# Earlier slots for a batch's input projection and attention input in a turn-ordered mixer and attention kernel

## The chip, the cores and the metric

The kernel runs on one core of one Trainium2 chip. The time is the device time of that core in microseconds (us) for one execution; the result is the median of the runs. Engines are named as in the profile: PE (matrix products; PEld its weight loads), DVE, ACT, POOL, and SP, which here only issues DMA transfers.

## What is computed

A batch is 512 tokens of 256 channels; there are eight. Each goes through a gated convolution mixer, through attention with 16 heads of width 16, and through four experts. Cut to what the change touches:

```python
# mixer, x of one batch normalised twice before
xi, z = split(xn @ in_w.T + in_b)          # 2 x 512 channels
xc = silu(causal_conv4(xi) + conv_b)
gate = sigmoid(mean((xc @ xproj_w.T)[..., C part]))
y = (xc * gate + D * xc) * silu(z)
x1 = x + norm(y @ out_w.T + out_b + residual)
# attention on a normalised x1
h = rms(norm(x1), n1_w)
q, k = rms(heads(h @ wq.T), qn_w), rms(heads(h @ wk.T), kn_w)
v = heads(h @ wv.T)
ao = softmax(causal(q @ k.T / 4)) @ v @ wo.T
# then experts(x + ao), a last norm and a residual
```

## The kernel before

There are two stages. `experts` comes second and is not touched. The first, `mixer_attention_experts`, runs in **turns**. In a turn, four batches are under way at once (the arguments of `turn`): `mix` is in the mixer, `qkv` (the batch before it, also called `nxt`) gets its queries, keys and values, `att` is in attention, and `tail` gets its output projection. Turn 0 and turn 1 have no `att`, turns 8 to 10 have no `mix`. Turns 3 to 6 are one loop; the others are written out. `tail` exists from turn 3 on.

A turn has 8 pairs of heads times 5 units, that is 40 **slots** (0 to 39). All engines go through the slots in order, and each engine runs its instructions in program order. In every slot PE does `scores` of the pair under way (L979, L980), which ACT turns into exponentials (L566), and `scores_for_max` for the pair two further on (L963, L964), whose row maxima DVE takes (`maxima`, L771 or L767). Each of the two has two banks, so `scores_for_max` of a slot needs DVE's maxima of two slots before. From slot 30 on, `scores_for_max` works on pair 0 of the next batch.

Everything else has its slot in a table. FRONT holds the products of the mixer and of the attention input: `zt` (transposed mixer input), `in` (input projection, eight products of six matmuls), `ht` (transposed attention input), `gate`, `qk` (query and key products of four token tiles), `v`, `qt` (transposed chunks of q and k), `out` (output projection; each entry takes its own slot and the next). ODD holds the value sums (`pv`), the output transposes (`ot`, `ot-`) and the tail. Single numbers say when an engine does a step: SILU, Y (the gated product on DVE), STATS_OUT, X1 (x1 in its slot and the two after, its statistics at X1 + 3), HZ (the normalised attention input), STATS and NORM (the next batch's first norm), GUESS, NEWTON, SCALE (the normalisation of q and k on DVE). The convolution takes eight slots from one slot after the second `in` entry.

FRONT's products share three banks in turn, in the order of the table. ACT and DVE split each transposed chunk into a high and a low part (L514, L680). The q and k chunks are then stored to DRAM by SP (`store_qk`, L343: eight transfers, two for each chunk, each pair after a wait for its chunk) and loaded again, widened, into one of four slots of `qS` and `kS` (`stack`, L357 and L358). `stack` of pair 0 of the next batch waits for the eight stores and for the scores of slot 24, `stack` of pair 7 for those of slot 19, `stack` of pair 1 of the next batch for those of slot 29.

SP's own order in a turn, by p (the pair, five slots each): `load_residual` at p = 1, `stack` of pair p + 4 at every p, `store_xr` (the tail's result, L370, 512 KB) after the `stack` of p = 3, `store_qk` ahead of the `stack` of p = 4. DVE's `o_norm` (L788) of the first quarter of `att`, in slot 22, writes the tile that `store_xr` reads, and so waits until that store has landed (`xr_stored`). DVE's first convolution step overwrites the tile that POOL has stored (`xin`, L497), and waits for that store to land.

Of the kernel before, what the change touches and what calls it, by code (L numbers as in the profile page):

```python
# [113 lines left out]
def alone(eng, passed):  # L114


    eng.sem_inc(passed, 1)


def one(b):  # L120

    return slice(b, b + 1) if isinstance(b, int) else bass.ds(b, 1)


def of_batch(t, b):
    return t[b] if isinstance(b, int) else t[bass.ds(b, 1)].rearrange("b p i d -> (b p) i d")


def mixer_attention_experts(nc, d, scratch, out):
# [21 lines left out]
    with ExitStack() as ctx:  # L151
        def sem(name):
            return ctx.enter_context(nc.semaphore(name))
# [6 lines left out]
        with ExitStack() as first:  # L160
            def sb(name, shape, dt=F32):
                return first.enter_context(nc.sbuf_tensor(name, shape, dt))
# [16 lines left out]
            for name, n in (("norm_w", KC), ("norm_b", KC), ("in_b", 2 * IC), ("conv_w", 4 * IC),  # L179
# [34 lines left out]
            v = sb("v", [P, NT, H, 32])  # L214
# [17 lines left out]


            MT = 1
            FRONT = {"zt": [0, 0], "in": [2, 3, 4, 5, 6, 7, 8, 9], "ht": [12, 12], "gate": [15],
                     "qk": [14, 14, 14, 16], "v": [26, 27, 28, 29], "qt": [22, 22, 24, 24], "out": [18, 20]}
            ODD = {"pv-": [0], "ot-": [3], "t-": [7, 9], "wo-": [12, 17], "pv": [14, 25, 34], "ot": [22, 28, 37],
                   "mt": [UNITS * p + MT for p in range(NPAIR)]}
            SILU, Y, STATS_OUT, X1, HZ, STATS, NORM = 13, 16, 23, 25, 32, 33, 38
            GUESS, NEWTON, SCALE = 17, (18, 18), 19  # L240

            def due(table, name, slot):
                return [i for i, s in enumerate(table[name]) if s == slot]

            def in_order(table):
                return [f"{name}{i}" for slot in range(NPAIR * UNITS) for name in table for i in due(table, name, slot)]

            f_order, o_order = in_order(FRONT), in_order(ODD)
            fb = Banks(banks[0:3], [sem(f"front_full{i}") for i in range(3)],
# [44 lines left out]
            def all_turns(eng, turn):  # L294

                assert B > 4
                turn(0, None, None, None, None, 0)
                turn(1, None, None, 0, 0, 1)  # L300
                turn(2, None, 0, 1, 1, 2)
                with eng.Fori(1, B - 3) as a:
                    turn(a + 2, a - 1, a, a + 1, a + 1, a + 2)
                turn(B - 1, B - 4, B - 3, B - 2, B - 2, B - 1)
                turn(B, B - 3, B - 2, B - 1, B - 1, None)
                turn(B + 1, B - 2, B - 1, None, None, None)
                turn(B + 2, B - 1, None, None, None, None)

            def of_pair(att, nxt, pair):

                if pair < NPAIR:
                    return None if att is None else (att, pair)
                return None if nxt is None else (nxt, pair - NPAIR)
# [4 lines left out]
            def is_first(b):  # L318
                return isinstance(b, int) and b == 0

            with nc.Block() as block:

                @block.sync
                def _(sp):

                    for dst, src in ((win_f, d["in_w"]), (vecs[:], d["vecs"])):
                        sp.dma_start(dst, src).then_inc(w_loaded, 16)
                    for dst, src in ((out_b[:], d["out_b"]), (wc, d["xproj_w"][:, :, 1 + HD:1 + 2 * HD]),
                                     (wout[:], d["out_w"]), (wqkv_f, d["wqkv"]), (wo[:], d["wo"])):
                        sp.dma_start(dst, src).then_inc(rest_loaded, 16)  # L330

                    def store_qk(t, b):


                        for c in range(4):
                            fb.wait_moved(sp, t, f"qt{c}")
                            alone(sp, passed)
                            for part in range(2):
                                if c < 2:
                                    dst = q_dram[one(b), :, part, :, c, :].rearrange("b r d t -> (b r) d t")  # L340
                                else:
                                    dst = k_dram[one(b), :, :, part, c - 2, :].rearrange("b r d t -> (b r) d t")
                                sp.dma_start(dst, qk_parts[c][:, part, :].bitcast(F32)).then_inc(qk_out[c], 16)  # L343

                    def stack(b, pair):

                        s = pair % SLOTS
                        if pair == 0:
                            for c in range(4):
                                sp.wait_ge(qk_out[c], 32 * b + 32)  # L350
                            alone(sp, passed)
                        if pair >= SLOTS or not is_first(b):
                            sp.wait_ge(st_full, b * PU + (pair - SLOTS + 1) * UNITS)
                            alone(sp, passed)
                        q = q_dram[one(b), pair].rearrange("b l d h t -> (b l d) (h t)").unsqueeze(1)
                        k = k_dram[one(b), pair].rearrange("b d l h t -> b (d l) (h t)")
                        sp.dma_start(qS[0:4 * HD, s, :, :].bitcast(F32), q.to_broadcast([2 * HD, 2, 2 * T])).then_inc(stacked[s], 16)  # L357
                        sp.dma_start(kS[0:4 * HD, s, :, :].bitcast(F32), k.to_broadcast([2, 2 * HD, 2 * T])).then_inc(stacked[s], 16)  # L358

                    def load_residual(t, b):  # L360
                        ob.wait_full(sp, t, "t-1")
                        alone(sp, passed)
                        sp.wait_ge(xin_stored, 16 * (b + 1))
                        alone(sp, passed)
                        sp.dma_start(otok[:], of_batch(xr_dram, b)).then_inc(res_loaded, 16)

                    def store_xr(t, b):
                        ob.wait_moved(sp, t, "wo-1")
                        alone(sp, passed)
                        sp.dma_start(of_batch(xr_dram, b), otok[:]).then_inc(xr_stored, 16)  # L370

                    def turn(t, tail, att, nxt, qkv, mix):
                        for p in range(NPAIR):
                            if p == 4 and qkv is not None and att is None:
                                store_qk(t, qkv)
                            if p == 4 and qkv is not None and att is not None:
                                store_qk(t, qkv)
                            if p == 1 and tail is not None:
                                load_residual(t, tail)
                            if of_pair(att, nxt, p + 4) is not None:  # L380
                                stack(*of_pair(att, nxt, p + 4))
                            if p == 3 and tail is not None:
                                store_xr(t, tail)

                    all_turns(sp, turn)
                    sp.wait_ge(xr_stored, 16 * B)

# [116 lines left out]
                def _(act):  # L504
# [7 lines left out]
                    def move_hi(t, use, dst, w, ready):  # L512
                        bank = fb.wait_full(act, t, use)
                        activation(dst, bank[:], copy, scale=w).then_inc(ready, 1)  # L514
# [57 lines left out]
                    def turn(t, tail, att, nxt, qkv, mix):  # L572
                        for slot in range(PU):
# [15 lines left out]
                            if mix is not None:  # L589
                                for c in due(FRONT, "zt", slot):  # L590
                                    move_hi(t, f"zt{c}", zT_h[:, c, :], at["norm_w"][:, c:c + 1], z_hi)
                                for m in due(FRONT, "in", slot):
                                    if is_first(mix) and m == 0:
                                        act.wait_ge(w_ready, 1)
                                    in_proj(t, m)
                                if is_first(mix) and slot == FRONT["in"][-1]:
                                    act.wait_ge(rest_loaded, 16 * 5)
                                    activation(wqkv_h[:], wqkv_f, copy).then_inc(w_hi, 1)
                            if qkv is not None:
                                for c in due(FRONT, "ht", slot):  # L600
                                    move_hi(t, f"ht{c}", zT_h[:, c, :], at["n1_w"][:, c:c + 1], h_hi)
                            if mix is not None and slot == SILU:
                                silus(t, mix)
                            if mix is not None and due(FRONT, "gate", slot):
                                gate(t)
# [922 lines left out]
```

## Time and profile before

| | us |
|---|---|
| median of 3 runs | 1666.69 |
| the runs | 1657.67 to 1670.97 |
| device time of the profiled execution | 1666.33 |
| its span (first to last instruction) | 1664.6 |

The first stage takes the first 985 us or so of the span, the experts the rest. The profile's page gives busy times and, in 40 slices, the shares and the granted PE clock. The time line gives instructions with the idle time before them and what ended it. One execution was profiled; durations below are its own.

### The profile page before, as it was taken

To read this page: it belongs to the slowest core of one execution; us is meant where nothing else is said; L and a number is where in the kernel's file an instruction comes from. 1 tells how busy PE (TensorE), PEld (TensorE's weight loads), DVE (VectorE), ACT (ScalarE), POOL (GpSimd) and SP (SyncE) were. 2 spreads that over 40 slices of the span, in tenths; PEclk is the share of its full clock that TensorE was granted. 3 is DMA by queue.
4 is the path that set the end of the run, shared out by engine and by line. 5 is a ranking of instruction groups with operands and counts; after the bars stand their busy time and mean duration, and the time that the engine had idled before them with its cause. 6 is when DMAs were issued, how large, how long until landed. Compare 5 with 4: busy or idle time off the path is not lost. (4 is left out here: it accounts for less than half of the span.)

```text
span 1664.6 us, 23116 instructions
## 1 busy us (share of the span) xinstructions
PE 1413.3 (85%) x8000; PEld 1106.3 (66%) x8000; DVE 815.1 (49%) x1974; ACT 637.6 (38%) x1108; POOL 263.7 (16%) x362
## 2 busy tenths in 40 slices
PE   5374888969879799697869838999999999999997
PEld 4253665746657566475556527888888889897986
DVE  6555675757747667576454304232324242424232
ACT  3040543536426346363433305333334242414140
POOL 4251424124141141322000000000000000000000
PEclk9676897979979799798987867999999999999999
DMA  2003232232311322313231114010101010101000
GB/s 78 13 26 105 70 94 75 66 102 86 106 65 63 108 79 75 106 54 127 77 98 64 46 53 182 1 39 1 38 0 38 0 38 0 38 0 39 1 13 13
DMA packets 47517, 94.67 MB, mean 57 GB/s; under 512 B 4304, under 2 KB 26064, under 8 KB 47056
## 3 DMA queue, kind: packets, MB, share of 16 engines
q1 hardware_dynamic: 42832, 80.61, 15.0%
q0 software_dynamic: 3456, 12.58, 2.3%
q8 instruction: 38, 0.62, 0.2%
q10 hardware_dynamic: 1152, 0.52, 0.1%
q14 instruction: 39, 0.32, 0.1%
HBM read 59.63 MB, written 33.55 MB: 56 GB/s over the span
## 5 line engine op out<-in xcount | busy, mean ns | idle before, releaser
L771 DVE TENSOR_REDUCE mxs<-bank 128x1 f32<-128x512 f32 (+2 forms) x384 | 183.3, 508 | 246.6 <-PE bank L964 234.0
L963 PE MATMUL bank<-kS,qS 96*128 96x512 f32 (+3 forms) x512 | 199.3, 433 | 113.0 <-DMA kS<-k_dram 95.7
L566 ACT ACTIVATE pt<-bank 128x512 f32<-128x512 f32 x320 | 190.4, 597 | 203.1 <-PE bank L980 200.4
L979 PE MATMUL bank<-qS,kS 98*128 98x512 f32 (+3 forms) x512 | 191.5, 419 | 13.6 <-DMA qS<-nmT 13.1
L963 PEld LDWEIGHTS bank<-kS,qS 96*128 96x128 f32 x512 | 116.2, 227 | 117.6 <-issue 50.9
L979 PEld LDWEIGHTS bank<-qS,kS 98*128 98x128 f32 x512 | 111.2, 217 | 24.3 <-DMA qS<-nmT 13.9
L1247 ACT ACTIVATE exact<-bank 128x512 f32<-128x512 f32 x80 | 47.9, 599 | 201.0 <-PE bank L1446 196.3
L964 PE MATMUL bank<-mask_q,ident 128*128 128x128 bf16 x512 | 123.0, 249 | 0.0
L1345 DVE TENSOR_TENSOR h_l<-exact,h_h 128x512 fp32r<-128x512 f32 x80 | 55.0, 692 | 135.2 <-ACT h_h L1248 135.0
L980 PE MATMUL bank<-mask_k,ident 128*128 128x128 bf16 x512 | 120.5, 245 | 0.0
L1360 DVE SCALAR_TENSOR_TENSOR xr_sb<-bank,wts,xr_sb 128x192 f32<-128x192 f32 x128 | 47.5, 413 | 129.2 <-PE bank L1460 129.2
L1446 PE MATMUL bank<-h_h,e_l_h 128*128 128x512 f32 x256 | 101.3, 396 | 0.0
L1446 PE MATMUL bank<-h_l,e_l_h 128*128 128x512 f32 x256 | 101.0, 395 | 0.0
L1446 PE MATMUL bank<-h_h,e_l_l 128*128 128x512 f32 x256 | 101.0, 395 | 0.0
L992 PE MATMUL bank<-pt,v 128*32 128x512 f32 (+3 forms) x1024 | 91.4, 506 | 7.7 <-PEq L106 7.7
L1254 ACT ACTIVATE hidden<-bank 128x512 f32<-128x512 f32 x96 | 57.5, 599 | 103.8 <-PE bank L1446 103.8
L980 PEld LDWEIGHTS bank<-mask_k,ident 128*128 128x128 bf16 x512 | 53.2, 104 | 54.5 <-issue 40.3
L1460 PE MATMUL bank<-e_down_sb,hidden 128*128 128x192 f32 x512 | 84.5, 326 | 0.0
L964 PEld LDWEIGHTS bank<-mask_q,ident 128*128 128x128 bf16 x512 | 54.3, 106 | 43.7 <-issue 17.0
L1460 PEld LDWEIGHTS bank<-e_down_sb,hidden 128*128 128x128 f32 x512 | 83.1, 190 | 0.1
L992 PEld LDWEIGHTS bank<-pt,v 128*32 128x32 f32 x1024 | 33.5, 123 | 59.3 <-issue 52.4
L693 DVE SCALAR_TENSOR_TENSOR xc<-xi,vecs,xc 128x512 f32<-128x512 f32 x96 | 71.1, 782 | 0.4
(220 smaller groups left out, 3021.2 us busy)
## 6 DMA issues: line engine op xcount, KB each, us to landing
qS<-q_dram SPq DMA_DIRECT2D x64, 256.0 KB
kS<-k_dram SPq DMA_DIRECT2D x64, 256.0 KB
q_dram<-qkT SPq DMA_DIRECT2D x32, 256.0 KB
x_sb<-in_x POOLq DMA_DIRECT2D x8, 512.0 KB, 4.5
x_dram<-u POOLq DMA_DIRECT2D x8, 512.0 KB, 8.2
xr_dram<-xc POOLq DMA_DIRECT2D x8, 512.0 KB, 9.6
k_dram<-sq SPq DMA_DIRECT2D x16, 256.0 KB, 5.0
k_dram<-hz SPq DMA_DIRECT2D x16, 256.0 KB, 3.7
```

The costliest lines, as they stand in the source:

```text
L566: activation(pt[:, k % PTS, :], st_bank[k % 2][:], ACT.Exp).then_inc(exp_done, 1)
L693: last = stt(xc[:, m, :], xi[:, m, j:j + T], w, xc[:, m, :], ALU.mult, ALU.add)
L771: last = nc.vector.tensor_reduce(m[:, h * 4 + i:h * 4 + i + 1], t[:, c:c + w], AX.X, ALU.max)
L963: mm(t[:, c:c + w], qS[0:SR, s, h, i * P:(i + 1) * P], kS[0:SR, s, h, 0:w], start=True, stop=False)
L964: last = mm(t[:, c + i * P:c + w], ident16[:], mask_q[:], start=False, stop=True)
L979: mm(t[:, c:c + w], kS[0:SR + 2, s, h, j * P:(j + 1) * P], qS[0:SR + 2, s, h, j * P:T], start=True, stop=False)
L980: last = mm(t[:, c:c + P], ident16[:], mask_k[:], start=False, stop=True)
L992: last = mm(bank[32 * q:32 * (q + 1), j * P:T], v[:, j, h * CH + pair, :], pt[:, (pair * UNITS + n) % PTS, c:c + w], start=(j == 0), stop= ...
L1254: UB.now_moved(activation(hid[kind][:, m, :], t[:], ACT.Gelu), 2 + n)
L1345: tt(split_into[name][1][:, m, :], exact[:, k % 2, :], split_into[name][0][:, m, :].bitcast(F32), ALU.subtract).then_inc(lo_ready, 1)
L1446: last = mm(t[:], w, moving[source][v][:, c, :], start=(c == 0 and j == 0), stop=(c == chunks - 1 and j == 2))
L1460: last = mm(t[:, i * DO:(i + 1) * DO], hid[e][:, c, tok], w[:, c, :], start=(c == 0), stop=(c == HC - 1))
```

## The change

Only the table of slots changes, and SP's position of `store_qk`. Each number is the slot of a step: the input projection goes from slots 2 to 9 to slots 1 to 6, the attention input from 12 to 7, its products from 14 to 16 to 8 to 11, the transposed chunks from 22 to 24 to 16 to 18. The convolution follows, from slots 4 to 11 to slots 2 to 9. The gate goes from 15 to 13, SILU from 13 to 11, Y from 16 to 15. The output projection goes later, from 18 to 20, with its statistics, X1, HZ and STATS one or two slots later. `store_qk` goes from p = 4 to p = 3.

```diff
@@ -232,12 +232,12 @@
             MT = 1
-            FRONT = {"zt": [0, 0], "in": [2, 3, 4, 5, 6, 7, 8, 9], "ht": [12, 12], "gate": [15],
-                     "qk": [14, 14, 14, 16], "v": [26, 27, 28, 29], "qt": [22, 22, 24, 24], "out": [18, 20]}
+            FRONT = {"zt": [0, 0], "in": [1, 1, 2, 2, 3, 4, 5, 6], "ht": [7, 7], "gate": [13],
+                     "qk": [8, 9, 10, 11], "v": [26, 27, 28, 29], "qt": [16, 17, 18, 18], "out": [20, 22]}
...
-            SILU, Y, STATS_OUT, X1, HZ, STATS, NORM = 13, 16, 23, 25, 32, 33, 38
-            GUESS, NEWTON, SCALE = 17, (18, 18), 19
+            SILU, Y, STATS_OUT, X1, HZ, STATS, NORM = 11, 15, 25, 27, 33, 34, 38
+            GUESS, NEWTON, SCALE = 13, (14, 14), 14
@@ -371,9 +371,9 @@
                         for p in range(NPAIR):
-                            if p == 4 and qkv is not None and att is None:
+                            if p == 3 and qkv is not None and att is None:
                                 store_qk(t, qkv)
-                            if p == 4 and qkv is not None and att is not None:
+                            if p == 3 and qkv is not None and att is not None:
                                 store_qk(t, qkv)
```

The first place is SP in turn 7 (written out), from the load of pair 7 to the load of pair 0 of the next batch. `xr_dram<-otok` is `store_xr`, `q_dram` and `k_dram` are the eight stores, `front_moved` a chunk that DVE has split, `o_moved` the tail's result in place. Before:

```order
L357 DMA qS<-q_dram 64x1x1024 [waits st_full]
L358 DMA kS<-k_dram 64x1x1024
L370 DMA xr_dram<-otok 128x4x256 [waits o_moved]
L343 DMA q_dram<-qkT 8x16x512 [waits front_moved1]
L343 DMA q_dram<-qkT 8x16x512
L343 DMA q_dram<-qkT 8x16x512 [waits front_moved2]
L343 DMA q_dram<-qkT 8x16x512
L343 DMA k_dram<-sq 128x512 [waits front_moved0]
L343 DMA k_dram<-sq 128x512
L343 DMA k_dram<-hz 128x512 [waits front_moved1]
L343 DMA k_dram<-hz 128x512
L357 DMA qS<-q_dram 64x1x1024 [waits qk_out3,qk_out2,qk_out0,qk_out1,st_full]
```

The same place in the changed kernel:

```order
L343 DMA q_dram<-qkT 8x16x512 [waits front_moved2]
L343 DMA q_dram<-qkT 8x16x512
L343 DMA q_dram<-qkT 8x16x512 [waits front_moved0]
L343 DMA q_dram<-qkT 8x16x512
L343 DMA k_dram<-sq 128x512 [waits front_moved1]
L343 DMA k_dram<-sq 128x512
L343 DMA k_dram<-hz 128x512 [waits front_moved2]
L343 DMA k_dram<-hz 128x512
L357 DMA qS<-q_dram 64x1x1024 [waits st_full]
L358 DMA kS<-k_dram 64x1x1024
L370 DMA xr_dram<-otok 128x4x256 [waits o_moved]
L357 DMA qS<-q_dram 64x1x1024 [waits qk_out3,qk_out2,qk_out0,qk_out1,st_full]
```

The load of pair 7 and `store_xr` now stand behind all eight stores and their waits.

The second place is ACT around the two Silu instructions (L525, L526) in turn 2, as the difference of the two kernels; `qk_raw` and `sq` are the copy and the squares of one query and key product, `pt` the exponentials.

```order
 L525 ACT_TABLE_LOAD
 L525 ACTIVATE sz<-sz 128x2048
 L526 ACTIVATE xc<-xc 128x2048
+L534 ACTIVATE qk_raw<-bank 128x512
+L538 ACTIVATE sq<-bank 128x512
 L566 ACT_TABLE_LOAD
 L566 ACTIVATE pt<-bank 128x512
-L570 ACTIVATE oTs<-bank 128x512
-L534 ACTIVATE qk_raw<-bank 128x512
-L538 ACTIVATE sq<-bank 128x512
-L534 ACTIVATE qk_raw<-bank 128x512
-L538 ACTIVATE sq<-bank 128x512
```

One copy and its squares, the last of the four, now stand directly behind the Silu pair; the other three went ahead of it.

## Rows read from the trace of the kernel before

**Rows 1.** The page: busy time by engine, the granted clock in slices, one transfer (us to landing).
```profile
PE 1413.3 (85%) x8000; PEld 1106.3 (66%) x8000; DVE 815.1 (49%) x1974; ACT 637.6 (38%) x1108; POOL 263.7 (16%) x362
...
PEclk9676897979979799798987867999999999999999
...
xr_dram<-xc POOLq DMA_DIRECT2D x8, 512.0 KB, 9.6
```

**Rows 2.** Who waited for whom, PE: us in total, times, longest.
```profile
PE bank L963 <- DMA kS<-k_dram: 95.7, 9, 18.5
...
PE bank L963 <- DVE mxs L771: 14.7, 18, 2.4
```

**Rows 3.** The same view, DVE.
```profile
DVE rc L788 <- DMA xr_dram<-otok: 13.1, 7, 5.3
```

**Rows 4.** PE's time line: start us, us, instruction, idle before it and its releaser.
```profile
376.25 0.49 PE L979 MATMUL bank<-qS,kS 98*128 98x512 f32 x1 [0.38 <-DMA qS<-nmT]
...
452.71 0.39 PE L979 MATMUL bank<-qS,kS 98*128 98x512 f32 x1
...
463.75 0.79 PE L963 MATMUL bank<-kS,qS 96*128 96x512 f32 x1 [10.59 <-DMA kS<-k_dram]
...
475.77 0.50 PE L979 MATMUL bank<-qS,kS 98*128 98x512 f32 x1
...
480.62 0.48 PE L979 MATMUL bank<-qS,kS 98*128 98x512 f32 x1
...
873.38 0.80 PE L963 MATMUL bank<-kS,qS 96*128 96x512 f32 x1 [9.23 <-DMA kS<-k_dram]
```

**Rows 5.** Stretches: us, busy by engine (instructions), PEclk, DMA share, GB/s.
```profile
452.00:464.00 12.00, 1.41 (x11) 1.13 (x9) 3.02 (x13) 1.14 (x3) 3.83 (x8) 0.63 0.41 115
464.00:476.00 12.00, 12.00 (x64) 6.85 (x64) 6.70 (x21) 2.74 (x6) 2.83 (x6) 0.52 0.15 52
103.70:108.90 5.20, 0.00 (x0) 0.01 (x1) 5.04 (x8) 2.33 (x3) 0.00 (x0) 0.81 0.00 0
108.90:114.30 5.40, 5.38 (x14) 4.30 (x15) 0.69 (x1) 3.54 (x5) 2.98 (x3) 0.55 0.00 0
```

**Rows 6.** SP's time line in turn 4.
```profile
429.24 0.57 SPq L357 DMA_DIRECT2D qS<-q_dram  x1
...
430.70 0.41 SPq L370 DMA_DIRECT2D xr_dram<-otok  x1
...
448.88 1.22 SPq L343 DMA_DIRECT2D k_dram<-hz  x2
453.40 0.64 SPq L357 DMA_DIRECT2D qS<-q_dram  x1
```

**Rows 7.** DVE's time line in turn 4.
```profile
423.05 2.73 DVE L704 SCALAR_TENSOR_TENSOR sz<-th,d,sz 128x512 f32<-128x512 f32 x4
...
432.79 2.49 DVE L759 TENSOR_TENSOR qk_raw<-qk_raw,rqk 128x512 f32<-128x512 f32 x4
...
439.64 0.26 DVE L788 RECIPROCAL rc<-bank 128x16 f32<-128x16 f32 x1 [1.31 <-DMA xr_dram<-otok]
...
445.83 0.74 DVE L680 SCALAR_TENSOR_TENSOR hz<-bank,vecs,hz 128x512 fp32r<-128x512 f32 x1
```

**Rows 8.** Instructions of line 370, `store_xr`.
```profile
DMA to landing us min/median/max: 2.9/9.0/9.3
```

**Rows 9.** ACT's time line around the Silu pair of turn 4.
```profile
409.29 1.28 ACT L525 ACT_TABLE_LOAD   x1
...
414.31 1.28 ACT L566 ACT_TABLE_LOAD   x1
```

**Rows 10.** POOL's time line at the end of turn 4.
```profile
472.65 0.23 POOL L414 TENSOR_SCALAR sm<-mv 128x4 f32<-128x4 f32 x1 [14.46 <-DVE mv L665]
...
476.36 4.84 POOL L425 TENSOR_SCALAR xc<-u,mv,sm 128x256 f32<-128x256 f32 x4
...
482.02 0.75 POOL L497 DMA_DIRECT2D xr_dram<-xc  x1
```

## The prediction

> **What bounds the kernel now.** I read the page first: PE is busy 85% of the span, DVE 49%, and the granted clock is below full mostly in the first half [rows 1]. The first stage is 985 us of the span; the experts are untouched. Then the waits. PE's largest is for the load of kS, 95.7 us in 9 pieces; the next, for DVE's maxima, is 14.7 us in 18 [rows 2]. PE's time line places the large one: once a turn, in slot 30, at the first scores_for_max of the next batch. Turn 4 starts at 376.25, its slot 30 at 452.71, and PE then idles 10.59 us, to 463.75; turn 5 starts at 480.62 [rows 4]. A turn thus takes 104.4 us, and with its start as zero slot 30 begins at +76.5 and goes on at +87.5.
>
> The stall costs more than its own length. From 464 to 476, PE is busy all the time with a granted clock of 0.52 [rows 5], so at the lower level, 1.2 GHz, for nearly all of it, after an idle stretch. Slots 30 to 34 with a value sum fill these 12.0 us; the same cycles at full clock are 12.0 x 0.52 = 6.2 us. So 5.8 us are lost per turn. The five slots after them, 475.77 to 480.62 [rows 4], run at full clock: 0.97 us each, with one transposition among them. In all, a steady turn holds some 16 us that an earlier arrival of kS could give back.
>
> Why kS is late: SP's row. DVE finishes the last q/k chunk at 445.83 + 0.74 = 446.57 [rows 7], SP issues the last stores until 450.10, waits for them to land, issues the loads of pair 0 at 453.40 [rows 6], and kS is there at 463.75 [rows 4], 10.3 us after.
>
> **What the change removes.** The last chunk leaves DVE in slot 18 and not 24. The load of pair 0 must still wait for slot 24's scores, because it writes into the place they read. In my working below those end at about +69, so kS lands at +79, before slot 30 is reached. The stall of slot 30 goes: -11.0 us, and -5.8 us of clock.
>
> **What it adds.** I went through turn 4 slot by slot, each engine in its new order, with the durations of the before trace. Five places take time.
>
> *Front, slots 1 to 21.* Moved work costs PE the same; what counts is what hid the waits. Input products in slot 1 wait for the transposed input that slots 1 and 2 hid: +0.6. `qk0` one slot behind `ht`, and not two: +0.7. The Silu block on ACT takes 1.28 us of table load, two passes, and 1.28 us of table load behind it, 6.3 us in all [rows 9]. It was covered by three query and key products and a value sum; now slots 11 and 12 hold one product and a tail product, so the gate waits about 1.0 us. The last `qk` copy and squares stand behind Silu, DVE waits for the squares, and its normalisation (2.49 us for the scaling, Y's 2.73 us next to it [rows 7]) is late: `qt0` waits 1.5 us, slots 18 to 21 together 1.8 us for maxima queued behind Y. Together +5.6, less about 2.8 us that like waits and the two chunks of slot 24 cost before: +2.8 at slot 24 or 25. DVE ends the last chunk at about +59.6 (before: +70.3).
>
> *SP, slot 19 on.* This is the term that decides. `store_xr` was issued at 430.70, 1.46 us after the load of pair 7 [rows 6], long before the q/k stores. DVE's `o_norm` of slot 22 waited for its landing until 439.64, 8.9 us after, and so cost DVE 1.31 us [rows 6, 7]. These waits sum to 13.1 us over 7 turns [rows 3]. Now both stand behind the stores. The stores' issues end 3.5 us after the last chunk (446.57 to 450.10 [rows 6, 7]), at +63.1; the load of pair 7 goes out at +63.2, `store_xr` at +64.7, and lands at +73.7. DVE has only some 4.5 us of work between the last chunk and `o_norm`, so it stands still for 9 us in slot 22. With `o_norm` (0.75) and one maximum (0.7), slot 25's scores_for_max can start at +75.2. PE reaches it at +69.4: a stall of 5.8 us. The load of pair 7, needed at the same point, lands at +73.5 by the 10.3 us above and hides beside it. Until slot 30, DVE and PE keep step: PE is there at +85.0, where it was at +76.5.
>
> Is 9.0 us the right landing? The rows give 2.9 as minimum and 9.0 as median [rows 8]. The Trainium skill, "DMA: Bandwidth & Descriptors", Queues, rings and completion order, says that each DMA engine takes its ring in order and that a transfer with an outer dimension of two runs on two engines only. By it the full-width store finishes behind the two-engine load of kS, so 9 us stays; were 2.9 right, the sum would come out 6 us a turn lower. The traced store had the same load directly ahead of it as the changed one will, so I take the median, and keep 2.9 for the range.
>
> *Rear, slots 30 to 39.* The old stall hid a chain: x1 statistics on DVE, two norms on POOL, the attention input on DVE, the next statistics, two norms again, the mixer input. On POOL the two norms take 3.7 us (472.65 to the next instruction at 476.36 [rows 10]). At full clock, slots 30 to 33 last under 4 us (0.97 each at most), so DVE waits in slot 33, and PE 1.6 us for it, and 2.2 us more in slot 37 behind the next statistics. Slots 30 to 39 then take 6.2 + 4.85 + 3.8 us and about 1.2 in small waits, 16.1 us; before, they took 16.9 from +87.5.
>
> *Next turn's start.* The store of `xin` lands 9.6 us after its issue [rows 1], which comes 9.4 us after the statistics [rows 10]. Convolution step 0, two slots earlier now, waits for it about 4 us, of which 0.7 reach PE.
>
> **Sum of a steady turn.** +85.0 to slot 30, +16.1 to the next turn, +0.7: 101.8 against 104.4. My slot sums leave small gaps out, so +1: a gain of 1.6 us. Then the clock. After an idle stretch of 5.2 us in turn 1 the clock fell too and stayed at 0.55 for 5.4 us of full work [rows 5]; such a phase costs 2.5 us (a little under half of it). The new stall of 5.8 us is as long, so I charge 0.6 of it, 1.5 us. A steady turn gains about 0.
>
> **Sum of the kernel.** Turns 3 to 6: 0. Turn 2 has no tail, so no `store_xr` wait; it gives back about 16 us and pays the front, 2 to 3 us for pair 7, and the rear: -4. Turn 1 is a chain without attention; the chunks come some 5 us earlier there: -5. Turn 7 has no next batch to prepare, so less in the rear: -2. Turn 8 has no mixer: its slots are short, its stall of 9.23 us [rows 4] and the clock behind it, 15 us, go; it pays a wait for `store_xr` of 6: -9. Together -20 us. Against the profiled execution, span 1664.6, that is 1644.6; the device time lies 1.7 above the span and the median 0.4 above that: **1647 us**.
>
> **The rivals.**
>
> *A. The gain is kept.* If `store_xr` lands in 2.9 us, or DVE's wait does not reach PE, 5.8 us and the clock term of 1.5 go in turns 3 to 8, 44 us in all: 1603 us. For it: the minimum of rows 8. Against it: the load of kS is directly ahead of the store in every turn but the last.
>
> *B. Slower.* One mechanism: `store_xr` is later than I have it. It is queued behind 2 MB of stores and a load. If it lands 6 us later (each q/k store and the load in front finish before it starts), the stall in slot 25 is 12 us, longer than the one removed, and the clock falls with it for the whole length, +2.5 and not 1.5: 7 us more in six turns, +42: 1689 us. It turns slower than before from 3.5 us more per turn on. For it: before, `store_xr` had no store ahead of it. Against it: the stores land about 3 us after the last issue (450.10 to 453.40 [rows 6]), so most of them are gone. The Trainium skill, "TensorE: Matmul & The Clock Gate", Part 1, has the array at half rate after an idle stretch, which fits rows 5; it counts against each new stall.
>
> *C. Slot 30 still waits,* so that the change does not do what it says. kS of pair 0 then had to land 6 us later than the +79 I have. The chunks are done 9 us before the load may be issued, so I give it little; its price lies inside B.
>
> **How the numbers follow.** Forecast (1630 to 1665): 0.50. A (below 1630): 0.22. B and C (above 1665): 0.28. Faster or slower by over 1%, about what a measurement of this kernel can tell from no change, is below 1650 and above 1683. The forecast's case gives 0.28 to faster and 0.22 to same; A is faster; B gives 0.13 to same and 0.15 to slower. So faster 0.50, same 0.35, slower 0.15. The range goes to A's 1603 and short of B's 1689: 1603 to 1683, with about 1 in 10 left out at either end.
>
> **What would show it.** In the changed trace: no wait of PE for kS in slot 30 (falls with C). DVE's wait for `xr_dram<-otok` grows from 13.1 us to about 50 (8 to 9 in each of six turns); if it stays below 20, A. PE's wait for DVE's maxima grows from 14.7 to 50 or 60 us, most of it in slots 25, 33 and 37. The steady turn is 100 to 105 us; the low clock after slot 30 is gone, and in its place a shorter one follows slot 25. SP issues `store_xr` some 10 us later in the turn than before. If the turn is 104 us but DVE's wait for the store is small, the front or rear term is mis-sized; if ACT's Silu block starts later than +36, the front term.

## The result and the profile after

The changed kernel takes 1723.45 us (median of 4 runs, 1715.93 to 1732.15) against 1668.44 us (4 runs) before: a ratio of 1.035, 95% interval 1.028 to 1.041. That is slower, and it lies above the predicted range. The profiled execution has a span of 1723.1 us against 1664.6, 58.5 us more.

From the page of the changed kernel, busy time by engine and the granted clock:

```profile
PE 1438.5 (83%) x8000; PEld 1116.1 (65%) x8000; DVE 834.9 (48%) x1974; ACT 640.1 (37%) x1108; POOL 268.0 (16%) x362
...
PEclk9676988988979889898787775999999999999999
...
xr_dram<-otok SPq DMA_DIRECT2D x8, 512.0 KB, 10.8
```

The number of instructions is the one of [rows 1]. PE is busy 25 us longer for the same matmuls, so more of them ran at the low clock; the other 33 us are idle time. Who waited for whom (us in total, times, longest):

```profile
DVE rc L788 <- DMA xr_dram<-otok: 78.9, 7, 13.4
...
PE bank L963 <- DVE mxs L771: 60.2, 17, 11.3
...
PE bank L979 <- DMA qS<-nmT: 37.5, 14, 6.3
...
PE bank L963 <- DMA kS<-k_dram: 20.3, 2, 14.5
PE bank L893 <- DVE qk_raw L759: 20.1, 7, 4.9
PE bank L888 <- DVE zT_l L680: 18.8, 14, 2.8
...
PE bank L924 <- ACT xc L526: 13.5, 7, 3.4
```

The wait for kS of [rows 2] falls from 95.7 us to 20.3. It is gone from slot 30 in turns 2 to 8; left are one wait of 14.5 us in turn 1 and one of 5.9 us in turn 2, the latter in slot 25 and for pair 7. In its place PE waits 60.2 us for maxima (14.7 in [rows 2]). DVE waits 78.9 us for `store_xr` to land (13.1 in [rows 3]). PE's wait for `qS<-nmT`, an 8 KB transfer of the negated maxima that ACT issues, grows too. It was, in the kernel before:

```profile
PE bank L979 <- DMA qS<-nmT: 13.1, 7, 3.9
```

Turn 5 shows the exchange; it starts at 515.55. SP's time line, which answers to [rows 6]:

```profile
573.00 3.56 SPq L343 DMA_DIRECT2D q_dram<-qkT  x4
576.76 3.30 SPq L343 DMA_DIRECT2D k_dram<-sq  x2
580.24 1.82 SPq L343 DMA_DIRECT2D k_dram<-hz  x2
582.40 0.63 SPq L357 DMA_DIRECT2D qS<-q_dram  x1
583.12 0.60 SPq L358 DMA_DIRECT2D kS<-k_dram  x1
583.97 0.41 SPq L370 DMA_DIRECT2D xr_dram<-otok  x1
587.17 0.59 SPq L357 DMA_DIRECT2D qS<-q_dram  x1
```

DVE's time line, to [rows 7], with the last q/k chunk and `o_norm`'s first instruction:

```profile
575.82 0.74 DVE L680 SCALAR_TENSOR_TENSOR hz<-bank,vecs,hz 128x512 fp32r<-128x512 f32 x1
...
595.82 0.26 DVE L788 RECIPROCAL rc<-bank 128x16 f32<-128x16 f32 x1 [13.41 <-DMA xr_dram<-otok]
```

PE's time line, to [rows 4]: the last scores of slot 25 that need no new data, the scores_for_max that wait, the value sum behind them, and the turn's slot 35:

```profile
587.30 0.48 PE L979 MATMUL bank<-qS,kS 98*128 98x512 f32 x1
...
597.32 0.80 PE L963 MATMUL bank<-kS,qS 96*128 96x512 f32 x1 [9.46 <-DVE mxs L771]
...
598.18 4.49 PE L992 MATMUL bank<-pt,v 128*32 128x512 f32 x32
602.60 0.69 PE L979 MATMUL bank<-qS,kS 98*128 98x384 f32 x1
...
621.83 0.80 PE L979 MATMUL bank<-qS,kS 98*128 98x512 f32 x1 [3.13 <-DMA qS<-nmT]
```

And the stretches of 3 us around it, to [rows 5]:

```profile
587.00:590.00 3.00, 0.86 (x7) 0.51 (x5) 0.00 (x0) 1.20 (x2) 0.00 (x0) 1.00 0.44 112
590.00:593.00 3.00, 0.00 (x0) 0.00 (x0) 0.00 (x0) 0.00 (x0) 0.00 (x0) 0.51 0.12 45
593.00:596.00 3.00, 0.00 (x0) 0.00 (x0) 0.18 (x1) 0.00 (x0) 0.00 (x0) 0.50 0.13 49
596.00:599.00 3.00, 1.68 (x6) 0.64 (x10) 2.90 (x10) 0.00 (x0) 0.00 (x0) 0.50 0.12 45
599.00:602.00 3.00, 3.00 (x24) 0.96 (x20) 2.18 (x9) 0.00 (x0) 0.37 (x2) 0.50 0.08 34
```

From 590 to 596 no engine computes anything but one instruction of DVE. All that goes on is a transfer on 0.12 of the 16 DMA engines, which is two of them, at 45 GB/s. Those are the loads of kS. The trace's records of single packets show the queue: from 590 to 593 packets of 4 KB, the row size of kS, run two at a time and nothing else does. Of the 512 packets of 1 KB of `store_xr`, 448 start before 587 and the last 64, which is the part of two engines in 16, only between 593.3 and 595.3, behind the first load of kS. `store_xr`, issued behind the first, lands at 583.97 + 11.8 = 595.8, and DVE, PE and ACT go on from there, PE at half clock: its value sum takes 4.4 us (598.18 to 602.60).

By turn, the time from slot 0 to the next slot 0 is, before and after: turn 2 97.6 and 108.7; turn 3 103.7 and 116.0; turn 4 104.4 and 115.2; turn 5 109.3 and 113.8; turn 6 108.8 and 112.0; turn 7 100.7 and 108.8; turn 8 90.8 and 99.4. The differences add up to 58.6 us; turn 1 and the experts give nothing.

### The profile page after: what moved, and what is told of

Read it like the earlier page. It is cut to its first block and busy times, and to the rows that moved or that the text cites. A ratio compares the mean times of both kernels' runs of the same rounds, so it can differ in the third digit from the quotient of the medians.

```text
span 1723.1 us, 23114 instructions
## 1 busy us (share of the span) xinstructions
PE 1438.5 (83%) x8000; PEld 1116.1 (65%) x8000; DVE 834.9 (48%) x1974; ACT 640.1 (37%) x1108; POOL 268.0 (16%) x362
## 3 DMA queue, kind: packets, MB, share of 16 engines
q1 hardware_dynamic: 42832, 80.61, 14.5%
## 5 line engine op out<-in xcount | busy, mean ns | idle before, releaser
L963 PE MATMUL bank<-kS,qS 96*128 96x512 f32 (+3 forms) x512 | 197.7, 430 | 83.2 <-DVE mxs L771 60.2
L979 PE MATMUL bank<-qS,kS 98*128 98x512 f32 (+3 forms) x512 | 192.5, 421 | 37.9 <-DMA qS<-nmT 37.5
L992 PE MATMUL bank<-pt,v 128*32 128x512 f32 (+3 forms) x1024 | 107.4, 577 | 7.9 <-PEq L106 7.9
L964 PEld LDWEIGHTS bank<-mask_q,ident 128*128 128x128 bf16 x512 | 53.7, 105 | 44.0 <-issue 17.6
L570 ACT ACTIVATE oTs<-bank 128x512 f32<-128x512 f32 x32 | 19.2, 599 | 168.2 <-PE bank L992 168.2
```

Of the source, the lines that this page charges most:

```text
L963: mm(t[:, c:c + w], qS[0:SR, s, h, i * P:(i + 1) * P], kS[0:SR, s, h, 0:w], start=True, stop=False)
L964: last = mm(t[:, c + i * P:c + w], ident16[:], mask_q[:], start=False, stop=True)
L979: mm(t[:, c:c + w], kS[0:SR + 2, s, h, j * P:(j + 1) * P], qS[0:SR + 2, s, h, j * P:T], start=True, stop=False)
L992: last = mm(bank[32 * q:32 * (q + 1), j * P:T], v[:, j, h * CH + pair, :], pt[:, (pair * UNITS + n) % PTS, c:c + w], start=(j == 0), stop= ...
```

## Experiments

Two theories at first. T1: the loss comes with SP's new order, in which pair 7's load and `store_xr` stand behind the eight q/k stores. T2: it comes with the table, whose front and rear lost their cover. e1 to e4 ran beside 8 runs of the kernel before (1668.59 us), e5 to e7 beside 7 (1670.39), e8 to e10 beside 7 (1672.51); each ratio goes by its own.

### e1: the changed table, SP's old order

```diff
-                            if p == 3 and qkv is not None and att is None:
+                            if p == 4 and qkv is not None and att is None:
                                 store_qk(t, qkv)
-                            if p == 3 and qkv is not None and att is not None:
+                            if p == 4 and qkv is not None and att is not None:
                                 store_qk(t, qkv)
```

> The changed kernel's table of slots, but SP's order as before: load of pair 7 and store_xr ahead of the eight q/k stores. Theory 1 (most of the loss is SP's order: DVE waits in slot 22 for a store_xr that is issued 10 us later in the turn, and PE waits for DVE in slot 25): DVE's wait for xr_dram<-otok falls from 78.9 us to 10 to 15, PE's wait for maxima from 60.2 us to about 15, and with the clock phases behind it the time falls from 1723 to 1650 to 1665. Theory 2 (most of the loss is the packed table: front and rear chains of DVE, ACT and POOL): the wait goes, but the other engines are as late as before, and the time stays above 1695.

Measured: 1684.23 us, ratio 1.010 (1.006 to 1.014). From the changed kernel that is -39 us; against the kernel before 16 us remain. Its waits:

```profile
PE bank L963 <- DMA kS<-k_dram: 41.2, 6, 13.0
PE bank L979 <- DMA qS<-nmT: 38.3, 17, 4.8
DVE rc L788 <- DMA xr_dram<-otok: 34.1, 7, 8.0
...
PE bank L963 <- DVE mxs L771: 8.6, 8, 2.2
```

PE's 60.2 us for the maxima fall to 8.6: T1 holds for some 70% of the loss (39 of 55 us). But it is not the gain that T1 alone expected. `store_xr` still costs DVE 34.1 us, kS still costs PE 41.2, and the wait for the 8 KB of `qS<-nmT` is as long as in the changed kernel. Something that both orders share is left.

### e2: only `store_xr` ahead of the stores

```diff
+                            if p == 3 and tail is not None:
+                                store_xr(t, tail)
                             if p == 3 and qkv is not None and att is None:
                                 store_qk(t, qkv)
...
-                            if p == 3 and tail is not None:
-                                store_xr(t, tail)
```

> The changed kernel with store_xr alone moved ahead of the q/k stores; the load of pair 7 stays behind them. If DVE's wait for store_xr is the whole of the slot 25 stall, this gives the same as e1_sp_back, 1650 to 1665. If the load of pair 7, which lands beside it, holds PE as well, PE's wait in slot 25 turns from DVE's maxima to kS, 4 to 7 us a turn in seven turns, and the time is 1690 to 1705.

Measured: 1715.0 us, ratio 1.027 (1.023 to 1.032), 8 us better than the changed kernel and 10 us above the upper end of what was expected. Instructions of line 370, and PE's waits:

```profile
DMA to landing us min/median/max: 2.9/3.0/3.3
...
PE bank L963 <- DMA kS<-k_dram: 65.7, 9, 15.5
PE bank L979 <- DMA qS<-nmT: 32.1, 14, 4.1
```

Without a load of kS directly ahead, the store lands in 3.0 us each time, and DVE's wait for it is gone. PE then waits in the same slot 25 for pair 7's kS, whose load is where it was. Two waits of nearly one length stood side by side, and removing one bares the other. This also settles the prediction's question on [rows 8]: the 9 us are time behind the kS load, and 3 us are the store's own.

### e3: the kernel before, its last chunks in slots 20 and 21

```diff
-"qt": [22, 22, 24, 24]
+"qt": [20, 20, 21, 21]
```

> The kernel before with one entry changed: the transposed q/k chunks in slots 20, 20, 21, 21 and not 22, 22, 24, 24; SP's order, front and rear stay. Theory 1: the gain that the change was after is there without its cost: kS of pair 0 is issued 5 to 6 us earlier, the stall of slot 30 falls from 10 us to 3 to 5, the clock stays up behind it, and the time is 1590 to 1620. Theory 2 (any earlier chunks only uncover the rear chain on DVE and POOL): 1645 to 1670.

Measured: 1653.34 us, ratio 0.991 (0.988 to 0.994). The stall of slot 30 can be removed with four numbers and nothing else moved: PE's wait for kS falls from 95.7 to 21.4 us. Only 15 us of the 74 arrive, which is theory 2's time and not theory 1's, but not for theory 2's reason. Other waits take their place:

```profile
PE bank L979 <- DMA qS<-nmT: 53.8, 25, 6.1
PE bank L893 <- DVE qk_raw L759: 21.8, 7, 3.5
```

The chunks now reach their slot before DVE has normalised them (21.8 us), and the 8 KB transfer waits 53.8 us. It is tiny and on another issuing queue than the loads, so a third theory was due. T3: what all of these kernels share is the load of kS itself, which keeps two DMA engines for over 8 us, and everything that has a share on those two engines queues behind it: `store_xr`, `qS<-nmT`, and the next kS.

### e4: the changed kernel, kS loaded in two pieces of 32 partitions

The source of kS is read twice, into partitions 0 to 31 and 32 to 63. In one transfer its outermost dimension is that factor of two. Written as two transfers, the outermost dimension is 32:

```diff
-k = k_dram[one(b), pair].rearrange("b d l h t -> b (d l) (h t)")
+k = k_dram[one(b), pair].rearrange("b d l h t -> (b d l) (h t)")
...
-sp.dma_start(kS[0:4 * HD, s, :, :].bitcast(F32), k.to_broadcast([2, 2 * HD, 2 * T])).then_inc(stacked[s], 16)
+for r in range(2):
+    sp.dma_start(kS[2 * HD * r:2 * HD * (r + 1), s, :, :].bitcast(F32), k).then_inc(stacked[s], 16)
```

and PE waits for 48 instead of 32 a pair. The same bytes move to the same places.

> The changed kernel with the kS load issued as two transfers of 32 partitions and not as one whose source has an outer dimension of two. If store_xr and the small qS<-nmT transfers are late because the kS load runs on two DMA engines with a share of 0.12 for 8 us and they queue behind it, store_xr lands in 4 to 6 us and not 10.8, the waits for qS<-nmT (37.5 us) fall below 10, the time is 1640 to 1670. If the lateness is only that of the issue, the landing stays near 9 us and the time within 10 us of 1723.

Measured: 1617.82 us, ratio 0.970 (0.966 to 0.975), 106 us less than the changed kernel and 22 us less than the lower end of what was expected. The transfers and the waits:

```profile
kS<-k_dram SPq DMA_DIRECT2D x128, 128.0 KB, 3.6
...
xr_dram<-otok SPq DMA_DIRECT2D x8, 512.0 KB, 4.3
...
DVE rc L789 <- DMA xr_dram<-otok: 37.6, 7, 7.8
PE bank L964 <- DVE mxs L772: 29.5, 19, 7.1
...
PE bank L964 <- DMA kS<-k_dram: 4.8, 2, 4.2
...
PE bank L980 <- DMA qS<-nmT: 0.6, 1, 0.6
```

A kS piece is there 3.6 us after its issue, `store_xr` lands in 4.3 us with two of them ahead, and the wait for the 8 KB is gone (37.5 to 0.6 us), although nothing near it was touched. That is T3. The Trainium skill, "DMA: Bandwidth & Descriptors", Queues, rings and completion order and Why a DMA increments its semaphore by 16 and not by 1, has a transfer run on the largest number of engines, up to 16, that divides the slowest dimension of both its sides; by that 2 before and 16 now. The share of 0.12 and these times agree. DVE's wait for `store_xr` is still 37.6 us. That is the issue order itself: with SP's old order (e7) it is 4.3 us.

### e5, e6, e7: the split on the kernel before, with early chunks, and with SP's old order

e5 is the kernel before with e4's edit. e6 is e5 with e3's four numbers. e7 is e4 with e1's edit, so the changed table in SP's old order.

> The kernel before with only the kS load issued as two transfers of 32 partitions. Theory 3 (the two-engine kS load is what both kernels wait behind): kS of pair 0 lands 6 us earlier, PE's 95.7 us wait in slot 30 falls to 40 to 55, some of the low clock goes, 1600 to 1630. If the load is late because of the chunks and stores ahead of it, the wait stays above 80 us and the time within 1% of 1668.

> The kernel before with the chunks in slots 20, 20, 21, 21 (e3) and the kS load in two transfers. The 53.8 us that PE waited for the small qS<-nmT transfers in e3 queue behind kS loads by theory 3 and go; the slot 30 wait is gone already: 1565 to 1590. If they are late of themselves (the maxima's chain on DVE and ACT), they stay: 1640 or more.

> The changed kernel's table, SP's order as before, kS load in two transfers. Against e5 it measures the table of slots alone with the queueing behind kS taken out of both. If the packed front costs 4 to 8 us a turn and the uncovered rear 3, and the slot 30 wait it removes is then 5 us a turn, it comes out at 1590 to 1615, near e5; theory 2, that the table itself is the loss, wants it 20 us or more above e5. DVE's wait for store_xr should be below 10 us in all.

Measured: e5 1596.2 us, ratio 0.958 (0.954 to 0.962); e6 1562.52 us, 0.937 (0.933 to 0.941); e7 1592.64 us, 0.954 (0.950 to 0.958). e5 and e6 are 3.8 and 2.5 us below the ranges that theory 3 gave them, e7 lies in its range.

Among the larger of PE's waits in e5, in e6 and in e7:

```profile
PE bank L964 <- DMA kS<-k_dram: 54.7, 8, 13.1
```

```profile
PE bank L894 <- DVE qk_raw L760: 23.5, 7, 3.5
...
PE bank L964 <- DMA kS<-k_dram: 11.2, 1, 11.2
```

```profile
PE bank L889 <- DVE zT_l L681: 25.5, 15, 3.6
...
PE bank L894 <- DVE qk_raw L760: 19.0, 7, 4.9
PE bank L964 <- DVE mxs L772: 15.0, 14, 1.8
```

By theory 3 the waits for `qS<-nmT` were to go: from e3 to e6 they fall from 53.8 us to 8.8.

Table, SP's order and load can now be set side by side, as ratios to the kernel before:

| | table before | table changed, SP's old order | table changed, SP's new order |
|---|---|---|---|
| kS in one transfer | 1 | 1.010 | 1.035 |
| kS in two | 0.958 | 0.954 | 0.970 |

Under the changed table, SP's order costs 0.025 (41 us) with the slow load and 0.016 (27 us) with the quick one. The table costs 0.010 with the slow load and nothing that can be measured with the quick one (-0.004, intervals overlap). With SP's order put back and the quick load, the whole changed table is worth no more than the old one. e6, with four numbers moved, beats it by 30 us and is 108 us below the runs of the kernel before that ran beside it (1670.39); only e10 below is level with it.

### e8, e9, e10: can the table's own losses be mended?

e8 is e7 with `out` and the steps behind it (STATS_OUT, X1, HZ, STATS) back in their old slots. e9 is e7 with the last query and key product ahead of the Silu block. e10 is e6 with the chunks one slot later.

```diff
 e8
-"out": [20, 22]
+"out": [18, 20]
-SILU, Y, STATS_OUT, X1, HZ, STATS, NORM = 11, 15, 25, 27, 33, 34, 38
+SILU, Y, STATS_OUT, X1, HZ, STATS, NORM = 11, 15, 23, 25, 32, 33, 38
 e9
-"qk": [8, 9, 10, 11]
+"qk": [8, 9, 10, 10]
 e10
-"qt": [20, 20, 21, 21]
+"qt": [21, 21, 22, 22]
```

> e7 with the rear of the table as before: out at 18 and 20, STATS_OUT 23, X1 25, HZ 32, STATS 33; the front stays packed. If the rear costs what its slots show (30 to 35 take 10.1 us in e7 and 7.0 in e6, some 3 us in six or seven turns), the time falls by 15 to 22 us, to about 1575. If the rear chain on POOL is merely shifted under another wait, it stays within 5 us of 1593.

> e7 with the last q/k product in slot 10 and not 11, so that no copy and squares stand behind the Silu block on ACT. If PE's wait at the first transposed chunk (19.0 us in 7) comes from those squares, DVE's wait for them (22.9 us in e4) and PE's go, and the time falls by 10 to 18 us, to 1575 to 1583. If the chunk is late because DVE has its maxima, Newton steps and scaling to do anyway, it stays within 5 us of 1593.

> e6 with the chunks one slot later, 21, 21, 22, 22. PE's wait for the scaled q/k (23.5 us in e6) should mostly go, since the scaling is done in slot 19 and a slot of PE work now covers it; kS of pair 0 is needed only in slot 30 and has some us of slack. Slack theory: 1545 to 1558. If the slack is used up by the one slot, slot 30 waits again and the time is 1565 or more.

Measured: e8 1596.5 us, ratio 0.954 (0.948 to 0.960); e9 1592.26, 0.953 (0.947 to 0.958); e10 1562.66, 0.932 (0.925 to 0.938). None differs from its parent by more than the runs do.

In e8 slots 30 to 35 fall from 10.1 to 7.0 us, so the rear of the changed table does cost the 3 us. But the stretch from slot 24 to slot 30, 11.3 us in e7, now takes 14.5 to 17.4. The cost moved. PE waits there, in slot 25 of every turn from 2 to 8, for the 8 KB transfer:

```profile
PE bank L980 <- DMA qS<-nmT: 16.0, 8, 3.1
```

The kS load is split in this kernel, so that load is not the only thing that can make this transfer late. What does it here was not tested. In e9 the wait for `qk_raw` falls from 19.0 to 8.6 us, and the wait of the gate (`L925 <- ACT xc`) rises from 13.4 to 21.3, because ACT comes to Silu later: again moved; by its median alone e9 is inconclusive. In e10 the wait for `qk_raw` falls from 23.5 to 4.6 us and the wait for kS comes back:

```profile
PE bank L964 <- DMA kS<-k_dram: 25.4, 7, 12.6
...
PE bank L894 <- DVE qk_raw L760: 4.6, 7, 1.1
```

Between slots 20 and 22 the chunks are either ahead of DVE or late for kS, with the same total.

Not tried: the new SP order alone on the kernel before. There DVE in slot 22 waits for `store_xr`, which would stand behind stores that wait for DVE's chunks of slot 24; neither could go first. Under the table of e3 and e6, whose last chunks are in slot 21, this does not hold, and it was not tried there either. So the cost of SP's order is measured under the changed table alone.

## Why the prediction was wrong

The forecast was 1647 us, faster or the same. It came out 3.5% slower, on the side of rival B and beyond its 1689 us.

**Right.** *What the change removes:* the stall of slot 30 is gone from turns 2 to 8. *The new stall and its place:* the decisive term was named as SP's order, with slot 22 for DVE and slot 25 for PE, and it is there. The wait for maxima was put at 50 to 60 us and is 60.2. In turn 5 the last chunk, put at +59.6, is done at +61.0.

What failed is not the path but the sizes of its terms: the credit in the front, SP's issues and the landing, the clock, and the 8 KB transfer, which was put at nothing. Turns 2 and 8 were credited with gains that did not come.

**Wrong, in a steady turn.** The mean of turns 3 to 6 is 114.3 us against 104.3 predicted. In four pieces:

| stretch | predicted | turns 3 to 6 | miss |
|---|---|---|---|
| slot 0 to 25 | 69.4 | 74.2 | +4.8 |
| stall in slot 25 | 5.8 | 7.8 | +2.0 |
| slot 25 to 30 | 9.8 | 12.4 | +2.6 |
| slot 30 to the next turn | 16.1 | 19.9 | +3.8 |
| lumps: start 0.7, gaps 1, clock 1.5 | 3.2 | in the above | -3.2 |

*The front term, +2.8.* It was +5.6 in waits less 2.8 "that like waits and the two chunks of slot 24 cost before". The waits were about right in their sum, 6.35 us in turn 5, though not one by one: slot 1 0.80 us against 0.6 predicted, `qk0` 1.52 against 0.7, the gate 1.46 against 1.0, `qt0` 2.57 against 1.5, and none for maxima in slots 18 to 21 against 1.8. The credit was too large, and the front had no clock term. With the queueing taken out, slots 0 to 29 take 80.3 us in e7 and 73.0 in e5 in turn 3, and 86.4 and 78.6 as a mean of turns 4 and 5: 7.3 to 7.8 us more for the changed table, not 2.8. In turn 3 PE is idle for 6.0 us of these slots in e7 and for 0.7 in e5, which is 5.3 of the 7.3: like waits are worth 0.7 there, and 2.1 in turn 4 of the kernel before, not 2.8. The other 2.0 us are longer work: PE is busy for 74.3 us and not 72.3 with the same matmuls, at a granted clock of 0.98 and not 1.00, and of 0.92 in slots 12 to 17, where the gate and `qt0` wait.

*SP, slot 19 on.* Two sizes were small. In turn 5 pair 7's load, put at +63.2, is issued at +66.9, and `store_xr`, put at +64.7, at +68.4; it lands at +80.3 and not +73.7. DVE waits 13.4 us for it there and not 9, and 78.9 in all, where some 50 were expected. The stores' issues end 5.5 us after the last chunk (576.56 to 582.06), not 3.5. Four issues are left in both kernels at that point; each pair took 2.62 and 1.22 us before (the latter in [rows 6]) and takes 3.30 and 1.82 now. And `store_xr` lands 10.8 us after its issue (median) against the 9.0 taken from [rows 8]. Both together are 3.8 us; only 2.0 of them show in the stall of slot 25, since PE came later too. Rival A's condition, a landing in 2.9 us, is met in e2, and the gain does not come even then: A had left out that pair 7's kS, due at the same point, hides right behind the store. The sum had it "beside it" at +73.5 and the rival forgot it.

*The clock, 1.5 us a turn.* The prediction charged 0.6 of a phase. From 590 to 602 the granted clock is 0.50, and the stretch of slots 25 to 30 is 2.6 us over. A second phase follows the wait before slot 35. Stretches of the changed kernel, as above:

```profile
618.00:622.00 4.00, 0.87 (x21) 0.43 (x9) 2.32 (x7) 0.60 (x1) 0.00 (x0) 0.85 0.22 70
622.00:626.00 4.00, 4.00 (x16) 2.67 (x16) 3.08 (x11) 1.46 (x3) 1.53 (x4) 0.50 0.13 51
```

PE is idle for 3.1 of the first 4 us and then works 4 us at half clock. The Trainium skill, "TensorE: Matmul & The Clock Gate", Part 1, sets the array at half rate after idling; these rows agree for each of the two stalls. A full phase should have been charged for each.

*Not in the sum at all: `qS<-nmT`.* 24 us more in PE's waits (13.1 to 37.5). Five of the eight longest stand at slot 35 (2.87 to 4.65 us, in turns 2 to 5 and 8). As a mean of turns 3 to 6 the wait there is 2.9 us, most of the +3.8 of the rear. In e7, without this wait, the same slots take 15.6 us, near the 16.1 of the sum: the rear term itself was right. It showed already in [rows 4], at 376.25, as `0.38 <-DMA qS<-nmT`, a row on which the prediction did not stop. The prediction cited that the kS load runs on two engines, and used it for one transfer only, `store_xr`. It holds for every transfer with a share on those two. Moving a stall takes the cover from all of them: in slot 30 PE had waited anyway while the two engines worked off their queue.

**Wrong, outside the steady turns.** Turn 2 was put at -4 and gave +11.1. It has no `store_xr`, but pair 7's load stands behind the stores there too (5.87 us of the wait for kS), and it pays front and rear like the others. Turn 8 was put at -9 and gave +8.6: its stall in slot 25 is 11.3 us, not 6; from its end to slot 30 it takes 12.7 us and not 9.8; and the low clock from slot 30 on did not go, since 18.5 us pass from there to the next turn (the sum had some 11), with the 8 KB transfer waited for again (3.14 us). Turn 1, -5, gave +0.7. By turn, the misses are 5.7, 15.1, 12.3, 10.8, 4.5, 3.2, 10.1 and 17.6 us for turns 1 to 8, 79 us, which is the distance of the spans (1723.1 - 1644.6 = 78.5). Nearly half, 38 us, lies in turns 1, 2 and 8, to which the prediction gave a sentence or two each.

**The weights.** The forecast rested on three rounded credits (the front, turns 2 and 8) and sized every new wait near the lower end of what its rows allowed. B's mechanism, "queued behind 2 MB of stores and a load", is the one that ran: `store_xr` landed 6.6 us later than in the sum in turn 5, B's own 6. The reason was B's in part only, since 3.7 of the 6.6 are a later issue. The stall stayed at 7.8 us and not B's 12 because PE was late as well. B should have held more than 0.28; a case in which several small terms all come out longer was in no rival. Of its other parts: C did not happen; that the turn would be 100 to 105 us did not either.

## To carry to other kernels

When a stall is moved, list all that waits during it, not only its releaser: transfers, maxima and tables that it hid come due together, and the row to look for is the small wait that already shows. Look at how many DMA engines a load runs on (its share in a stretch where it runs alone) before its place in the order is changed; here the shape of one load was worth 70 us on the kernel before, and the changed table of slots nothing. Undo one part with and without the common cause: the table of six kernels above told apart what the trace of one kernel could not.

## What the runs showed of the hardware

- **A load that reads its source twice over with that 2 outermost ran on two of 16 DMA engines.** Its 256 KB move at 45 GB/s (share 0.12, two packets under way at a time when it runs alone), and a piece of half the size with 32 outermost lands in 3.6 us. Splitting it took 70 us off the kernel before (4.2%) and 106 us off the changed one.
- **A transfer on another issuing queue waits behind it.** `qS<-nmT` is issued by ACT and has 8 KB; PE waited for it 37.5 us in total behind one-piece loads issued by SP, up to 6.3 us at once, and 0.6 us with the split (e4). It is not the only cause of this wait: e8 has 16.0 us of it with the split. POOL's store `xr_dram<-xc` went from 9.6 us [rows 1] to 5.1 in e5.
- **Removing a wait of one kind bares its twin:** the landing of `store_xr` went from 10.8 to 3.0 us in e2, and the kernel gained 8 us.
- **The second to fourth pass of the loop start 5 us slower than the first.** Turns 3 to 6 are four passes of one loop; turn 7 is written out. In e5, slots 0 to 6 take 17.2 us in turn 3, the first pass, 22.6, 23.1 and 23.4 in turns 4 to 6, and 17.3 in turn 7. DVE's time line of the kernel before shows where, in a row just after the start of turn 5:

```profile
487.79 0.69 DVE L771 TENSOR_REDUCE mxs<-bank 128x1 f32<-128x512 f32 x1 [4.68 <-issue]
```

DVE idles there with nothing to wait for that the profile shows. The packet records have a transfer of 8 KB of instructions at 485.9, inside this idle time. In e5 there is one at the same place in turns 4 to 6 (5.2 to 5.8 us after the start, with DVE idle until 7.1 to 7.8), and none in turns 3 and 7. This points to instructions that are fetched anew after the jump back; no run tested it. The prediction used turn 4, whose slots 0 to 6 took 19.3 us against 23.2 and 21.5 in turns 5 and 6, for all of turns 3 to 6.
